# Cross-attention over normalised audio: the set-up ahead of the first batch is rebuilt

**Profiler page.** One profiled execution on the slowest core, in us unless ns is written; L12 is line 12 of the kernel. 1 busy time (PEld: TensorE's weight loads), 2 busy tenths in 40 slices (PEclk: granted clock), 3 DMA queues, 4 the chain that ended last, 5 costly groups with the idle time before them and its releaser, 6 DMA issues.

```text
span 807.9 us, 19761 instructions
## 1 busy us (share of the span) xinstructions
PE 782.9 (97%) x7517; PEld 532.1 (66%) x7517; DVE 634.2 (78%) x1379; ACT 587.1 (73%) x1109; POOL 344.5 (43%) x344
## 2 busy tenths in 40 slices
PE   5978999999999999999999999999999999999997
PEld 4845667666676667666766667666676666665553
DVE  6678889778987879787887879778897887779851
ACT  4712867787777877788677877778677877777685
POOL 7474421964149530775129630584317741020000
PEclk9875999999999999999999999999999999999999
DMA  4864667075642768146660857336680653514300
GB/s 150 191 94 64 115 128 125 2 108 159 99 79 29 114 149 136 20 72 146 107 121 2 125 147 118 55 48 96 152 142 9 91 105 58 97 26 70 62 5 14
DMA packets 49885, 73.28 MB, mean 91 GB/s; under 512 B 13160, under 2 KB 43384, under 8 KB 49792
## 3 DMA queue, kind: packets, MB, share of 16 engines
q1 hardware_dynamic: 49104, 72.03, 49.9%
q10 hardware_dynamic: 688, 0.00, 0.0%
HBM read 25.78 MB, written 6.87 MB: 40 GB/s over the span
## 4 chain that ended last, share of the span: by engine, by line
PE 91%; DVE 3%; DMA 3%; ACT 1%; issue 1%; SPq 1%; ACTq 0%
PE mixed L733 25%; PE found L709 22%; PE sides L417 18%; PE scores L685 13%; PE sides L628 3%; PE found L714 2%; PE sides L664 2%; PE sides L647 2%; PE sides L652 1%; DMA audio<-in_ctx 1%; DVE piece_max L892 1%; DMA text<-in_x 1%; PE sides L659 1%; DVE audio L427 1%; PE sides L640 1%
## 5 line engine op out<-in xcount | busy, mean ns | idle before, releaser
L892 DVE TENSOR_REDUCE piece_max<-found 128x1 f32<-128x512 f32 x768 | 500.5, 683 | 105.2 <-PE found L709 102.6
L859 ACT ACTIVATE probs<-scores 128x512 f32<-128x512 f32 x811 | 441.2, 597 | 157.7 <-PE scores L685 151.3
L685 PE MATMUL scores<-q_rows,k_rows 51*128 51x256 f32 x1622 | 314.6, 310 | 0.8 <-ACT probs L859 0.6
L709 PE MATMUL found<-k_rows,q_rows 51*128 51x512 f32 x768 | 293.5, 459 | 5.4 <-DVE piece_max L892 2.7
L709 PEld LDWEIGHTS found<-k_rows,q_rows 51*128 51x128 f32 x768 | 144.6, 189 | 132.3 <-DVE piece_max L892 95.6
L733 PE MATMUL mixed<-probs,v_rows 128*17 128x256 f32 x3328 | 223.2, 382 | 0.4 <-ACT probs L859 0.4
L685 PEld LDWEIGHTS scores<-q_rows,k_rows 51*128 51x128 f32 x1622 | 207.4, 185 | 7.3 <-ACT probs L859 3.7
L733 PEld LDWEIGHTS mixed<-probs,v_rows 128*17 128x17 f32 x3328 | 74.6, 96 | 69.7 <-ACT probs L859 1.6
L427 POOL TENSOR_SCALAR audio<-audio,mean_var,rstd 128x256 f32<-128x256 f32 x91 | 110.2, 1221 | 21.7 <-DVE rstd L1008 19.2
L1118 POOL TENSOR_TENSOR rstd<-var_eps,minus_half 128x13 f32<-128x13 f32 x8 | 19.6, 2456 | 151.6 <-DVE var_eps L992 151.6
L1154 POOL CAST audio_hi<-audio_t 128x512 fp32r<-128x512 f32 (+1 forms) x49 | 27.7, 565 | 89.7 <-ACT audio_t L809 89.7
(11 more groups left out here) (112 smaller groups left out, 771.1 us busy)
## 6 DMA issues: line engine op xcount, KB each, us to landing
k_rows<-k_parts SPq DMA_DIRECT2D x360, 100.1 KB
audio<-in_ctx SPq DMA_DIRECT2D x24, 512.0 KB, 5.1
q_rows<-q_scratch SPq DMA_DIRECT2D x48, 128.0 KB, 4.6
q_scratch<-q_parts SPq DMA_DIRECT2D x8, 512.0 KB, 7.1
k_rows<-v_rows SPq DMA_DIRECT2D x24, 100.1 KB
text<-in_x SPq DMA_DIRECT2D x8, 256.0 KB, 2.8
residual<-in_x SPq DMA_DIRECT2D x8, 256.0 KB, 4.0
out_dram<-result SPq DMA_DIRECT2D x8, 256.0 KB, 2.6
```

The lines of the kernel that those rows point to most:

```text
L685: mm = nc.tensor.matmul(score_bank(b, at)[:, T * j:T * (j + 1)], k_rows[first:first + ALL_ROWS, 2 * q + j, P * c:P * (c + 1)], q_rows[firs ...
L709: mm = nc.tensor.matmul(bank[:, 0:FIND], q_rows[rows, b % 2, pair, P * c:P * (c + 1)], k_rows[rows, pair, FIND * piece:FIND * (piece + 1)] ...
L859: nc.scalar.activation(probs[:, k % PROBS, 2 * T * half:2 * T * (half + 1)], score_bank(b, at), ACT.Exp)\
L892: last = nc.vector.tensor_reduce(piece_max[:, q % 2, row, piece:piece + 1], bank[:, 0:FIND], AX.X, ALU.max)
```

**Timings so far.**

- median of 3 runs: 809.11 us (808.71 to 810.8)
- the profiled execution: its time, and its span: 810.05 us, 807.9 us
- TensorE matmul busy in the span: 782.9 us (97%)
- VectorE busy: 634.2 us (78%)
- ScalarE busy: 587.1 us (73%)
- GpSimd busy: 344.5 us (43%)
- share of TensorE in the chain that ended last: 91%

**Task.**

```python
a = _layer_norm(audio_kv, ln_gamma, ln_beta)            # (8, 1601, 256)
Q = (hidden_states @ Wq.T)                              # (8, 256, 256), 16 heads of 16
K = (a @ Wk.T)
V = (a @ Wv.T)
scores = jnp.einsum('bhtd,bhsd->bhts', Q, K) * scale
scores = jnp.where(mask, scores, -jnp.inf)
attn = jax.nn.softmax(scores, axis=-1)
out = jnp.einsum('bhts,bhsd->bhtd', attn, V)
return hidden_states + jnp.tanh(gate) * (out @ Wo.T)
```

**Patch.** The audio of batch 1 is loaded in the first stretch into buffers that are not yet in use (halves of the exponentials' buffer, residual, result and attn), not into the buffer of batch 0, and GpSimd normalises it from there into the audio buffer. The first uses of those buffers wait for that. The first audio is normalised in three groups of chunks (0 to 3, 4 to 7, 8 to 12), each with its own power and refinement; a refinement has three operations and not four. The order of units in the first stretch is written out, with V units between K units. The mask is loaded and turned first, and the weights of K, V and the output are turned between units. ScalarE writes the high part of every transposed audio unit (VectorE wrote it for XT4 to XT6). A quad's K rows are signalled by pair, mask rows first, and the search waits for the second pair at its middle. The cleared rows of batch 1 wait for the first maxima, and GpSimd's filling of the K rows of quads 1 to 3 no longer waits for the audio.

```diff
+FIRST_ORDER = "QT0 QP0 QP1 XT0 XT1 XT2 XT3 XT4 XT5 XT6 K0 V0 V1 K1 V2 V3 K2 K3 V4 V5 V6 V7 V8 K4 K5 K6 K7 V9 V10 V11 V12".split()
-HIGH_BY_ACT = 4
+FIRST_GROUPS = ((0, 4), (4, 8), (8, SC))
+SECOND_DMAS = -(-SC // 2)
...
-QUAD_DMAS = QUAD * len(K_ROWS) + 2
+PAIR_DMAS = (2 + 2 * len(K_ROWS), 2 * len(K_ROWS))
...
+        def second_audio(g):
+
+            if g < PROBS:
+                return probs[:, g, DC * D:DC * D + 2 * D].rearrange("p (c d) -> p c d", d=D)
+            return (residual, result, attn)[g - PROBS][:, :, :]
...
+        def load_second(sp):
+
+            for g in range(SECOND_DMAS):
+                if g < SECOND_DMAS - 1:
+                    sp.dma_start(second_audio(g), ctx[1, 2 * P * g:2 * P * (g + 1), :].rearrange("(c p) d -> p c d", p=P))\
+                      .then_inc(second_in[g], DMA)
+                else:
+                    sp.dma_start(second_audio(g)[0:SLAST, 0, :], ctx[1, (SC - 1) * P:S, :]).then_inc(second_in[g], DMA)
...
+            sp.dma_start(mask_u8[:, :], mask).then_inc(mask_in, DMA)
             load_audio(sp, 0, [0])
             load_weight(2)
             load_text(sp, 0)
             load_audio(sp, 0, range(1, AUDIO_DMAS))
-            sp.dma_start(mask_u8[:, :], mask).then_inc(mask_in, DMA)
-            for n in (0, 1, 3):
+            for n in (0, 1):
                 load_weight(n)
+            load_weight(3)
+            load_second(sp)
...
+                for par in range(2):
+                    row = TILE * par + MASK_ROW
+                    sp.dma_start(k_rows[row:row + 1, 2 * q:2 * q + 2, :].bitcast(F32),
+                                 bias_scratch[n:n + 1, :].unsqueeze(1).broadcast_to([1, 2, SPAD]))\
+                      .then_inc(pair_in[2 * q], DMA)
                 for j in range(QUAD):
                     frm = P // 2 * (q % 2) + HD * j
                     for row, part in K_ROWS:
                         first = TILE * (j % 2) + row
                         sp.dma_start(k_rows[first:first + HD, 2 * q + j // 2, 0:S].bitcast(F32),
                                      parts_of_k(n, q // 2)[frm:frm + HD, part, 0:S].bitcast(F32))\
-                          .then_inc(quad_in[q], DMA)
...
+                          .then_inc(pair_in[2 * q + j // 2], DMA)
...
                     load_text(sp, b + 2)
-                    load_audio(sp, b + 2)
+                    if b >= 0:
+                        load_audio(sp, b + 2)
...
                 if n == 0:
-                    pe.wait_ge(quad_in[q], DMA * QUAD_DMAS * (b + 1))
+                    wait_pair(pe, 2 * q, b + 1)
...
+                if n == BIG_FINDS // 2:
+                    wait_pair(pe, 2 * q + 1, b + 1)
...
+            def setup():                       # TensorE
+
+                transpose_mask()
+                transpose_weight(2)
+                for name in FIRST_ORDER:
+                    if name == "XT2":
+                        transpose_weight(0)
+                        transpose_weight(1)
+                    if name == "V4":
+                        pe.wait_ge(taken["MT"], 1)
+                        transpose_weight(3)
+                    kind, index, n, at = first_unit(name)
+                    free_side(-1, at)
+                    unit(kind, index, n, at)
+                pe.wait_ge(dve_ready, 1)
...
+                    if b == 0 and k == 0:      # ScalarE
+                        act.wait_ge(normed, SC + 2 * PROBS)
...
+            def setup():                       # VectorE
+
+                first, second, third = groups_of(0)
+
+                gather(0, *first[1:])
+                add_eps(*first, first[2])
+                centre(*first)
+
+                gather(0, *second[1:])
+                add_eps(*second, second[2])
+                take(*first_unit("QP0"))
+                gather(0, *third[1:])
+                add_eps(*third, third[2])
+                take(*first_unit("QP1"))
+                centre(*second)
+                centre(*third)
+
+                take(*first_unit("XT0"))
+                take(*first_unit("XT1"))
+                split_weights()
+                take(*first_unit("XT2"))
+                take(*first_unit("XT3"))
+                take(*first_unit("K0"))
+                for name in ("XT4", "XT5", "XT6", "K1", "K2", "K3"):
+                    take(*first_unit(name))
 
                 dve.wait_ge(normed, SC)
...
+                gather(1, 0, SC)
+                add_eps(*groups_of(1)[0], 2 * SC)
+                for name in ("K4", "K5", "K6", "K7"):
+                    take(*first_unit(name))
+                for link in range(3):
+                    refine(link, *groups_of(1)[0])
...
+                    if n == 1:                 # GpSimd, ahead of clear_negs(1)
+                        pool.wait_ge(max_turned, 1)
                     clear_negs(n)
...
-                    pool.wait_ge(audio_low, PER["XT"])
                     for q in range(1, QUADS):
                         ones_of_k(q)
...
+                    if n == 0:
+                        pool.wait_ge(taken["XT"], PER["XT"])
                     for c in range(SC):
-                        normalise(nc.gpsimd, c)
+                        normalise(nc.gpsimd, b + 2, c)
```

More of the change, by code:

```diff
@@ L106 @@
          for step, names in sorted(SIDES.items()) for name in names.split()]
[L108 to L116, removed]
+FIRST_ORDER = "QT0 QP0 QP1 XT0 XT1 XT2 XT3 XT4 XT5 XT6 K0 V0 V1 K1 V2 V3 K2 K3 V4 V5 V6 V7 V8 K4 K5 K6 K7 V9 V10 V11 V12".split()
+FIRST_AT = {f"{u[1]}{u[2]}": at for at, u in enumerate(UNITS) if u[3] == 1}
+FIRST_UNITS = [FIRST_AT[name] for name in FIRST_ORDER]
 PER = {k: sum(u[1] == k for u in UNITS) for k in {u[1] for u in UNITS}}
-HIGH_BY_ACT = 4
+FIRST_GROUPS = ((0, 4), (4, 8), (8, SC))
+SECOND_DMAS = -(-SC // 2)
 STATS_FROM = 20
@@ L270, in xattn_kernel @@
         rstd0 = sb("rstd0", [P, SC])
-        newton = sb("newton", [P, 3, SC])
+        newton = sb("newton", [P, 2, SC])
         rstd = sb("rstd", [P, SC])
@@ L312, in xattn_kernel @@
         audio_high = sem("audio_high")
-        first_high = sem("first_high")
         v_mask = sem("v_mask")
         audio_in = [sem(f"audio_in{g}") for g in range(AUDIO_DMAS)]
+        second_in = [sem(f"second_in{g}") for g in range(SECOND_DMAS)]
         text_in = sem("text_in")
@@ L321, in xattn_kernel @@
         q_cleared = sem("q_cleared")
-        quad_in = [sem(f"quad_in{q}") for q in range(QUADS)]
+        pair_in = [sem(f"pair_in{pair}") for pair in range(PAIRS)]
         w_loaded = [sem(f"w_loaded{n}") for n in range(4)]
@@ L328, in xattn_kernel @@
         ident_ready = sem("ident_ready")
-        audio_pad = sem("audio_pad")
         bias_ready = sem("bias_ready")
@@ L343, in wait, with wait_pair, wait_quad @@
             eng.wait_ge(semaphore, value)
+        def wait_pair(eng, pair, times):
+            eng.wait_ge(pair_in[pair], DMA * PAIR_DMAS[pair % 2] * times)
+        def wait_quad(eng, q, times):
+            for pair in (2 * q, 2 * q + 1):
+                wait_pair(eng, pair, times)
         def exists(b):
@@ L354, in side_units, with first_unit, raw_audio, audio_loaded @@
         def side_units(b, k):
[L356 to L360, removed]
+            return [(u[1], u[2], b + u[3], at) for at, u in enumerate(UNITS)
+                    if u[0] == k and b >= 0 and 0 <= b + u[3] < B]
+        def first_unit(name):
+            kind = name.rstrip("0123456789")
+            return kind, int(name[len(kind):]), 0, FIRST_AT[name]
+        def second_audio(g):
+            if g < PROBS:
+                return probs[:, g, DC * D:DC * D + 2 * D].rearrange("p (c d) -> p c d", d=D)
+            return (residual, result, attn)[g - PROBS][:, :, :]
+        def raw_audio(n, c):
+            return second_audio(c // 2)[:, c % 2, :] if n == 1 else audio[:, c, :]
+        def audio_loaded(n, c):
+            return (second_in[c // 2], DMA) if n == 1 else (audio_in[c // 4], DMA * (n if n > 1 else 1))
+        def groups_of(n):
+            if n == 0:
+                return [(m, lo, hi) for m, (lo, hi) in enumerate(FIRST_GROUPS)]
+            return [(len(FIRST_GROUPS) + n - 1, 0, SC)]
         def is_first(n, at):
@@ L421, in weight_bank, with normalise @@
         def weight_bank(n):
-            return (found[:, 1, :], found[:, 2, :], scores[:, 0, :], scores[:, 1, :])[n]
-        def normalise(engine, c):
-            engine.tensor_scalar(audio[:, c, :], audio[:, c, :], mean_var[:, c, 0:1], rstd[:, c:c + 1],
+            return (found[:, 1, :], found[:, 2, :], scores[:, 0, :], found[:, 0, :])[n]
+        def normalise(engine, n, c):
+            rows = P if c < SC - 1 else SLAST
+            engine.tensor_scalar(audio[0:rows, c, :], raw_audio(n, c)[0:rows], mean_var[0:rows, c, 0:1],
+                                 rstd[0:rows, c:c + 1],
                                  ALU.subtract, ALU.mult).then_inc(normed, 1)
@@ L440, in load_audio @@
                 else:
-                    if b == 0:
```

(157 more changed lines are left out.)

**Forecast.** The prediction took a chain through the second audio's transfer, ending in batch 0's first search at 49.05 us, as the bound; 6 us from it and 1 us from the cast gave 809.1 - 7 = 802 us, range 797.5 to 806.

**Outcome.** Change in run time: +1.4%.

The changed kernel is slower. Its median is 820.48 us (817.83 to 824.89, four runs) beside 809.68 us for the kernel before (four runs); the ratio is 1.0138, with a 95% interval of 1.0091 to 1.0185. The profiled execution took 820.34 us, with a span of 818.5 us (before: 810.05 and 807.9 us).

The account below looks back on a forecast made before the run.

Parts of the forecast that it names:

- the same thirteen subtractions: VectorE's normalisation of the first audio: thirteen subtractions, 4.65 us as before, so all audio is normalised near 21 us.
- the cast of the maxima: Cast that took 1.22 us beside a GpSimd memset; that memset now waits, so one microsecond more goes.
- later work is a full TensorE and keeps the shift: After the first search: TensorE is full, so the gain carries to the end, 809.1 - 7 = 802 us.
- the chain: Waits ending in batch 0's first search at 49.05 us, through second audio's transfer, VectorE's statistics, K4 to K7 takes, TensorE.
- the 2.59 us of waiting: TensorE's wait after the last V units, read as waiting for the K rows of quad 0.
- The search stayed VectorE's: First search: VectorE is busy 13.24 of 13.80 us, so the search moves as a whole.
- The feared delay: GpSimd's normalisation of second audio holds exponentials' and residual buffers, delays first scores 10 us, giving 812 us; slower: chance 0.04.
- 6 us from the chain: Up to the first search: audio transfer removed, K4 to K7 no longer wait for it, projections end 6 us earlier.
- 42 to 43 us: End of TensorE's remaining projections, run back to back, before the first search.
- four V units of 0.85 us ahead of K3: V among the K units in the first stretch: four V units, 0.85 us each, precede K3.
- the K rows ready near 32 us: K rows ready to leave near 32 us as before, with pair 0 landing near 41 us.

**Why the prediction was wrong.**

The forecast was 802 us, 7 us faster than before; the changed kernel took 820.5 us, 11 us slower. The direction was wrong.

**The main cause.** The change lets GpSimd fill the K rows with ones while VectorE subtracts the mean of the first audio, and such a subtraction waits until the running fill ends. Four subtractions took 2.45 to 3.47 us instead of 0.4 us, one for each fill of 2.9 us, and the nine of the last two groups took 13.4 us instead of 3.3 us, so that the last ended at 31.4 us. With the fills alone moved behind the splitting of the audio, the changed kernel fell from 820.5 to 809.9 us and its first search from 54.1 to 44.8 us. With three fills alone moved beside the end of the refinement and the subtractions, the kernel before rose from 810.0 to 817.2 us. That is the cause shown from both sides.

The Trainium skill states a rule that fits this in "SBUF — State Buffer", section "Who interferes with whom": a VectorE operation in a mode that uses two ports, which a `tensor_scalar` can enter, contends with GpSimd for a shared pair of ports, and whichever issues first has the pair for its whole instruction while the other is blocked. The traces agree in the main: a subtraction that began just after a fill of 3.00 us began took 3.04 us. One fits less well: the subtraction of 3.47 us began at 21.1 us beside a short copy by GpSimd, 0.4 us ahead of the next fill, and still ended only after that fill. No run shows which mode the subtractions ran in.

**The step that failed.** The prediction said that VectorE still has the same thirteen subtractions at 4.65 us, so that all audio is normalised near 21 us. In the changed kernel it was normalised only at 31.4 us. The duration was taken from a stretch in which GpSimd ran one short copy and no fill, and used for one in which it fills. That stretch already held a sign: beside the copy one subtraction took 0.79 us, where the others took about 0.4 us. The diff held another: a wait of GpSimd for the split audio was taken out. The prediction did not ask what GpSimd would then run beside, though it did notice the same effect elsewhere, in the cast of the maxima at 1.22 us beside a fill.

**The second cause, not seen at all.** The prediction said that later work is a full TensorE and keeps the shift. It does not: the batches from the first store to the sixth took 0.73 us more each. The change issues the mask rows of a quad ahead of its K rows, in every batch and not in the set-up only. The store of the maxima of a quad then stands directly behind twelve K rows, took up to 3.2 us to land instead of mostly 2.0 to 2.4 us, and the scores waited for it. With the mask rows put back last from batch 1 on, and nothing else, the kernel took 816.4 us, and five batches took 467.5 us as before the change, instead of 471.0 us; with the fills alone moved they still took 471.7 us. That this order is the cause is shown; that the landing behind the K rows is its whole mechanism is read from the traces only, for TensorE's waits for the maxima come to 2.5 us in all, less than the 3.65 us that five batches lost, and the issues of the store of the results and of the load of the residual also grew, from 0.40 and 0.47 us to 0.59 and 0.81 us.

**What was right.** The transfer of the second audio left the chain, and TensorE went from the last V unit to the first search without a gap. (That the 2.59 us of waiting there before the change were for the K rows, as the prediction read it, no run tests by itself.) The cast of the maxima fell from 1.22 us to 0.17 us. The search stayed VectorE's and moved as a whole. The feared delay, GpSimd's normalisation of the second audio holding back the exponentials, did not come: it ended at 68.8 us, and the first exponential started at 77.5 us.

**What was too large.** The prediction took 6 us from the chain up to the first search and 1 us from the cast. With the fills moved behind the splitting of the audio and the mask rows put back last from batch 1 on, the kernel took 805.5 us, 4.5 us faster than before (ratio 0.9953, interval 0.9936 to 0.9969), not 7. The cast gave its microsecond; the first search came at 44.6 us, where the prediction had 42 to 43 us, which is 4.4 us from the chain and not 6. The subtractions did end near 21 us there, but TensorE then ran its projections without a gap from 23.9 to 44.6 us, and the search followed them. K0 waited 0.7 us until VectorE had split two audio units and the weights. The granted clock was 0.57 in the mean between 20 and 30 us, that is mostly at the lower of its two levels (1.2 of 2.4 GHz), after TensorE had waited 2.9 us for a subtraction. The prediction put four V units of 0.85 us ahead of K3 and had the K rows ready near 32 us all the same; the four took 3.9 us, K0 started only 1.8 us earlier than before the change, and the K rows left from 34.7 us.

**What to carry to other kernels.**

When a change takes away a wait of GpSimd, list what VectorE does in the time into which GpSimd's work moves: a duration from the trace holds only for the neighbours that it was measured beside. In a profile, an engine that is "busy" all the time with a handful of instructions may be waiting inside them; compare the maximum of a group with its median, and see whether the long ones end where an instruction of the other engine ends. And where a helper is changed for the sake of the set-up, look for its calls in the steady state: an order that is harmless once can cost every batch.

**What the runs showed of the hardware.**

The wait depends on the kind of operation and not on its size. Beside the fills an operation of 13 elements with one tensor input and constants took 2.00 us, and subtractions of 256 elements 2.5 to 3.5 us. In the kernel before, the statistics ran beside fills at about 0.4 us each, and a subtraction of two tensors for the low part of K, one of them in PSUM, took 0.57 us beside a fill, as it did in the changed kernel where no fill ran. The wait is counted as busy time of VectorE, in no list of waits. The fills themselves took 2.9 to 3.0 us with and without VectorE's subtractions beside them. A copy by GpSimd, though, took 1.28 us beside the subtractions of the kernel before and 0.55 to 0.60 us in the other runs, so the wait may go the other way too; no run here tests that.

A short store (16 KB) that is issued directly behind twelve K rows of 100 KB took 2.7 to 3.2 us to land in the changed kernel, and 2.0 to 2.1 us there when SyncE paused for more than 1 us between them. In the kernel before and with the mask rows put back last, where two transfers of 13 KB stood between, it took mostly 2.0 to 2.5 us.
